# Product-key head pairs: gathered table rows are weighed in fours on GpSimd and summed on VectorE; place casts move to GpSimd

### What is the reference?

```python
q = (x @ Wq_pk).reshape(b, n, P, HEADS, DIM_KEY).transpose(2, 0, 1, 3, 4)
sim = jnp.einsum('pbnhd,pkhd->pbnhk', q, pk_keys)
scores, idx = jax.lax.top_k(sim, PK_TOPK)                      # 16 of 64 on both sides
index = idx[0][..., :, None] + NUM_KEYS * idx[1][..., None, :]
score = scores[0][..., :, None] + scores[1][..., None, :]
final_scores, pk_idx = jax.lax.top_k(score, FINAL_TOPK)        # 16 of 256 pairs
kv_scores = jax.nn.softmax(final_scores, axis=-1)
...
k = jnp.einsum('bnhk,bnhkd->bnhd', kv_scores, keys_table[ind])
v = jnp.einsum('bnhk,bnhkd->bnhd', kv_scores, values_table[ind])
# then a causal attention of the 8 heads over the sequence, and a projection
```

### What does the change do?

The ring holds 4 groups of 4 rows instead of 8 rows. GpSimd multiplies a group of 4 landed rows with their weights in place, in one instruction of 124x512; VectorE adds groups elementwise (3 additions of 124x512 for a tile), adds the two halves (one of 124x256), and TensorE turns the two remaining rows as two matmuls that add up in one bank. Three groups, 12 rows, are issued ahead of the dense steps instead of 8 rows. In g = 0 the groups stand at steps 20, 26, 32 and so on, in the others at 4, 11, 18 and so on; all stand in the order of GpSimd's and VectorE's programs. The casts of the places to floats go from VectorE to GpSimd, and the gathered tiles no longer have the value after the sixteenth: their second match_replace, and one half of a reduction, are left out.

```diff
@@ -76,9 +76,10 @@
 PAIRED = 52
 
 UNITS = [(0, 0), (0, 1), (1, 1)]
-GATHERED, PICKS, RING = 3, 16, 8
+GATHERED, PICKS, GROUP, RING, EARLY = 3, 16, 4, 4, 3
 MARKS_AT, SUMS_AT = {3: 0, 4: 1, 6: 2}, {7: 0, 8: 1, 9: 2}
 TAKEN = GATHERED * PICKS
+GROUPS = TAKEN // GROUP
 
 OWN = [2, 4, 6]
 NO = len(OWN)
...
@@ -748,12 +749,14 @@
                 @block.gpsimd
                 def _(pool):
                     link = self.chain(pool, s["step_pool"])
+                    link(pool.tensor_copy(self.PAIR_PLACE, self.PAIR_AT))
                     self.pair_keys(pool, link, following)
                     for t in range(GATHERED):
                         self.marked_keys(pool, t)
-                    self.whole_keys(pool, link)
-                    for i in range(RING):
-                        self.gather(pool, i)
+                    for t in range(GATHERED):
+                        self.whole_keys(pool, link, t)
+                    for q in range(EARLY):
+                        self.gather(pool, q)
 
             @block.tensor
             def _(pe):
@@ -2219,16 +2222,17 @@
             if t >= 2:
                 dve.wait_ge(s["candidates_ready"], t - 1)
         if step == 4:
-            if t < GATHERED:
-                dve.tensor_copy(self.SIDE_KEY[:, t], self.SIDE_AT[:, t])
-            dve.tensor_reduce(v16[:, :, 16], sides, AX.X, ALU.max).then_inc(s["sides_ranked"], 1)
+            some = slice(0, 4, 2 if t < GATHERED else 1)
+            dve.tensor_reduce(v16[:, some, 16], sides[:, some], AX.X, ALU.max).then_inc(s["sides_ranked"], 1)
             return
         for g in range(4):
             if step % 2 == 0:
                 last = dve.max(v16[:, g, 8 * r:8 * r + 8], sides[:, g])
             else:
                 if t < GATHERED and g % 2:
-                    dve.max_index(self.SIDE_AT[:, t, g // 2, 8 * r:8 * r + 8], v16[:, g, 8 * r:8 * r + 8], sides[:, g])
+                    last = dve.max_index(self.SIDE_AT[:, t, g // 2, 8 * r:8 * r + 8], v16[:, g, 8 * r:8 * r + 8], sides[:, g])
+                    if r:
+                        continue
                 last = dve.match_replace(out=sides[:, g], in_to_replace=v16[:, g, 8 * r:8 * r + 8], in_values=sides[:, g], imm_value=LOWEST)
         last.then_inc(s["rank_steps"], steps.ended("sides"))
 
@@ -2239,15 +2243,17 @@
         steps.wait(dve, "pairs")
         if step == 0:
             dve.wait_ge(s["candidates_ready"], t + 1)
-        if step == 4 and t < GATHERED:
-            dve.tensor_copy(self.PAIR_PLACE[:, t], self.PAIR_AT[:, t])
         for h in range(2):
+            gathered = t < GATHERED and h == 1
+            pairs = cand[:, h, 0:PAIRED - 2] if gathered else cand[:, h, :]
             if step % 2 == 0:
-                last = dve.max(top[:, h, 8 * r:8 * r + 8], cand[:, h, :])
+                last = dve.max(top[:, h, 8 * r:8 * r + 8], pairs)
             else:
-                if t < GATHERED and h:
-                    dve.max_index(self.PAIR_AT[:, t, 8 * r:8 * r + 8], top[:, h, 8 * r:8 * r + 8], cand[:, h, :])
-                last = dve.match_replace(out=cand[:, h, :], in_to_replace=top[:, h, 8 * r:8 * r + 8], in_values=cand[:, h, :], imm_value=LOWEST)
+                if gathered:
+                    last = dve.max_index(self.PAIR_AT[:, t, 8 * r:8 * r + 8], top[:, h, 8 * r:8 * r + 8], pairs)
+                    if r:
+                        continue
+                last = dve.match_replace(out=pairs, in_to_replace=top[:, h, 8 * r:8 * r + 8], in_values=pairs, imm_value=LOWEST)
         if step < 4:
             last.then_inc(s["rank_steps"], steps.ended("pairs"))
         else:
@@ -2275,6 +2281,7 @@
 
     def pair_keys(self, pool, link, g):
 
+        link(pool.tensor_copy(self.SIDE_KEY, self.SIDE_AT))
         a, b = self.SIDE_KEY[:, :, 0, :], self.SIDE_KEY[:, :, 1, :]
         link(pool.tensor_scalar(b, b, float(NK), float(NK * NK * g), ALU.mult, ALU.add))
         at, several = 0, lambda x, n: x.broadcast_to((P, GATHERED, n))
@@ -2291,6 +2298,7 @@
 
     def mark_picks(self, dve, t):
 
+        dve.wait_ge(self.s["step_pool"], 1)
         shape = (P, PICKS, PAIRED)
         dve.tensor_tensor(self.marks(t), self.w("places")[0:P].unsqueeze(1).broadcast_to(shape),
                           self.PAIR_PLACE[:, t].unsqueeze(2).broadcast_to(shape), ALU.is_equal).then_inc(self.s["mask_ready"], 1)
@@ -2305,29 +2313,44 @@
         dve.wait_ge(self.s["prod_ready"], t + 1)
         dve.tensor_reduce(self.KEY_SUM[:, PICKS * t:PICKS * t + PICKS], self.marks(t), AX.X, ALU.add).then_inc(self.s["ranked"], 1)
 
-    def whole_keys(self, pool, link):
-
-        pool.wait_ge(self.s["ranked"], GATHERED)
-        link(pool.tensor_copy(self.KEYS, self.KEY_SUM))
-
-    def gather(self, pool, i):
-
-        row = self.GATHER[:, i % RING, :]
-        pool.indirect_dma_start(row, None, self.dram["rows"], bass.IndirectOffsetOnAxis(ap=self.KEYS[:, i:i + 1], axis=0))\
-            .then_inc(self.table_rows_here[i % RING], 16)
-
-    def weigh_row(self, dve, g, i):
-
-        s = self.s
-        t, k = divmod(i, PICKS)
-        row, total, weight = self.GATHER[:, i % RING, :], self.WEIGHED[:, t, :], self.WEIGHT[:, t, k:k + 1]
-        dve.wait_ge(self.table_rows_here[i % RING], 16 * (TAKEN // RING * g + i // RING + 1))
-        if k == 0:
-            ins = dve.tensor_scalar(total, row, weight, None, ALU.mult)
+    def whole_keys(self, pool, link, t):
+
+        pool.wait_ge(self.s["ranked"], t + 1)
+        link(pool.tensor_copy(self.KEYS[:, PICKS * t:PICKS * t + PICKS], self.KEY_SUM[:, PICKS * t:PICKS * t + PICKS]))
+
+    def gather(self, pool, q):
+
+        for r in range(GROUP):
+            at = self.KEYS[:, GROUP * q + r:GROUP * q + r + 1]
+            pool.indirect_dma_start(self.GATHER[:, q % RING, r, :], None, self.dram["rows"], bass.IndirectOffsetOnAxis(ap=at, axis=0))\
+                .then_inc(self.table_rows_here[q % RING], 16)
+
+    def weigh_rows(self, pool, g, q):
+
+        t, k = divmod(GROUP * q, PICKS)
+        rows = self.GATHER[:, q % RING]
+        pool.wait_ge(self.table_rows_here[q % RING], 16 * GROUP * (GROUPS // RING * g + q // RING + 1))
+        pool.tensor_tensor(rows, rows, self.WEIGHT[:, t, k:k + GROUP].unsqueeze(2).broadcast_to((P, GROUP, 2 * D)), ALU.mult)\
+            .then_inc(self.s["rows_weighed"], 1)
+
+    def sum_rows(self, dve, q):
+
+        s, per = self.s, PICKS // GROUP
+        if q % per == 0:
+            return
+        dve.wait_ge(s["rows_weighed"], q + 1)
+        if q % per == 1:
+            one = self.GATHER[:, (q - 1) % RING]
         else:
-            dve.wait_ge(s["rows_weighed"], i)
-            ins = dve.scalar_tensor_tensor(total, row, weight, total, ALU.mult, ALU.add)
-        ins.then_inc(s["rows_weighed"], 1)
+            dve.wait_ge(s["rows_summed"], q - 1)
+            one = self.ROW_SUMS
+        dve.tensor_tensor(self.ROW_SUMS, one, self.GATHER[:, q % RING], ALU.add).then_inc(s["rows_summed"], 1)
+
+    def fold_rows(self, dve, q):
+
+        s, half = self.s, GROUP // 2
+        dve.wait_ge(s["rows_summed"], q)
+        dve.tensor_tensor(self.WEIGHED[:, q * GROUP // PICKS], self.ROW_SUMS[:, 0:half], self.ROW_SUMS[:, half:], ALU.add).then_inc(s["rows_summed"], 1)
 
     def cut(self, dve, link):
 
...
@@ -2595,8 +2622,9 @@
         SIDE_STEPS, PAIR_STEPS = {1: 0, 3: 1, 6: 2, 8: 3, 10: 4}, {2: 0, 5: 1, 7: 2, 9: 3, 12: 4}
         tile_at = lambda n: n // STEP if n % STEP == 0 and n // STEP < NT else None
         more = g + 1 < PKH // 2
-        weighed = lambda n: min(TAKEN, max(0, n - 3) * 4 // 7)
-        TAKEN_BY = next(n for n in range(N) if weighed(n) == TAKEN)
+        FROM, EVERY = (20, 6) if g == 0 else (4, 7)
+        group_at = lambda n: divmod(n - FROM, EVERY) if FROM <= n < FROM + EVERY * GROUPS else (GROUPS, 0)
+        SUMMED = FROM + EVERY * (GROUPS - 1) + 4
         sides = self.CW8[(g + 1) % 2]
         with self.block() as block:
             s = self.s
@@ -2629,11 +2657,13 @@
                         self.side_scores(pe, 0, sides, SIDES)
                     if n == 2:
                         self.keep(pe, 0.5, 5)
-                    if n == TAKEN_BY + 2:
-                        pe.wait_ge(s["rows_weighed"], TAKEN)
+                    if n == SUMMED + 2:
+                        pe.wait_ge(s["rows_summed"], GROUPS)
                         pe.wait_ge(s["out_done"], 2)
                         for t in range(GATHERED):
-                            last = pe.transpose(self.bank(5)[:, P * t:P * t + P], self.WEIGHED[:, t, :], self.w("ident")[0:P, 0:P])
+                            for half in range(GROUP // 2):
+                                last = pe.matmul(self.bank(5)[:, P * t:P * t + P], self.WEIGHED[:, t, half, :], self.w("ident")[0:P, 0:P],
+                                                 start=(half == 0), stop=(half == GROUP // 2 - 1))
                         last.then_inc(s["turned"], 1)
                     m = n - ahead
                     if m >= 0:
...
```

(36 more changed lines are left out.)

### What did one profiled run look like?

The page is one execution under the profiler, slowest core; times in us unless marked ns, Lnnn a source line. Parts: engine busy times, 40 slices in busy tenths (PEclk is TensorE's granted clock), DMA queues, the critical chain, the costliest instruction groups (busy, mean ns, idle before and its releaser), DMA issues. The chain is left out here.

```text
span 1720.3 us, 30268 instructions; the slowest of 8 cores (1707.2 to 1720.3 us)
## 1 busy us (share of the span) xinstructions
PE 1480.4 (86%) x8111; PEld 1020.6 (59%) x8111; DVE 1035.3 (60%) x3487; ACT 692.6 (40%) x1329; POOL 379.2 (22%) x542
## 2 busy tenths in 40 slices
PE   7988999899996788988668988998898998778787
PEld 4656567675576555566554565565565656565655
DVE  5656743555346555334768977977986775443534
ACT  3245452225531255423324544445444553333232
POOL 2100001000011000000248635824743740000200
PEclk9999998999998999888979998999999999998988
DMA  6300000000002300000011212222131211000000
GB/s 173 90 1 1 1 1 1 1 1 1 1 1 69 123 2 2 1 1 1 2 45 45 79 58 69 70 72 66 35 110 30 54 27 57 13 12 13 1 1 3
DMA packets 28795, 57.36 MB, mean 33 GB/s; under 512 B 14648, under 2 KB 18488, under 8 KB 27096
## 3 DMA queue, kind: packets, MB, share of 16 engines
q1 hardware_dynamic: 13272, 42.94, 8.1%
q0 software_dynamic: 15360, 12.49, 3.1%
HBM read 50.36 MB, written 0.10 MB: 29 GB/s over the span
## 5 line engine op out<-in xcount | busy, mean ns | idle before, releaser
L469 PE MATMUL psum<-nothing_bf,ident_bf 124*124 124x248 bf16 x2324 | 306.1, 292 | 68.5 <-PEq L454 52.9
L2651 PE MATMUL psum<-hidden,tables 128*128 128x372 f32 x768 | 316.4, 497 | 27.5 <-issue 14.0
L469 PEld LDWEIGHTS psum<-nothing_bf,ident_bf 124*124 124x124 bf16 x2324 | 279.4, 149 | 87.5 <-issue 83.9
L2316 POOL DMA_INDIRECT gathered_rows<-in_rows,picked_keys x192 | 248.9, 1296 | 96.3 <-issue 41.0
L2661 ACT ACTIVATE hidden<-psum 128x372 f32<-128x372 f32 x384 | 183.1, 481 | 196.7 <-PE psum L2624 147.1
L2624 PE MATMUL psum<-score_parts,pair_of_keys 128*128 128x372 f32 x384 | 236.6, 618 | 7.8 <-PEq L454 7.8
L2704 DVE SCALAR_TENSOR_TENSOR hidden<-psum,hidden 128x372 f32<-128x372 f32 x384 | 202.4, 535 | 37.8 <-ACT hidden L2661 16.5
L2651 PEld LDWEIGHTS psum<-hidden,tables 128*128 128x128 f32 x768 | 132.2, 193 | 106.2 <-issue 77.9
L1030 POOL TENSOR_TENSOR probs_t_of_part<-probs_t_of_part,weights_shared 124x124 f32<-124x124 f32 x48 | 23.5, 495 | 382.9 <-ACT probs_t_of_part L956 369.2
L2624 PEld LDWEIGHTS psum<-score_parts,pair_of_keys 128*128 128x128 f32 x384 | 74.8, 196 | 54.1 <-issue 11.0
L463 ACT ACT_TABLE_LOAD x47 | 60.3, 1283 | 94.5 <-PEq L454 94.4
(11 more groups left out here) (577 smaller groups left out, 2571.3 us busy)
## 6 DMA issues: line engine op xcount, KB each, us to landing
tables<-in_tables SPq DMA_DIRECT2D x8, 2048.0 KB, 8.4
windows<-in_x SPq DMA_DIRECT2D x12, 504.0 KB
score_parts<-score_parts SPq DMA_DIRECT2D x48, 93.0 KB
gathered_rows<-in_rows,picked_keys POOLq DMA_INDIRECT x192
layer_weights<-in_layers SPq DMA_DIRECT2D x5, 480.0 KB, 4.3
tables<-in_pack_late SPq DMA_DIRECT2D x1, 1872.0 KB, 7.9
weights_own<-in_pack_own SPq DMA_DIRECT2D x1, 1718.0 KB, 11.0
expert_hidden<-in_mixture SPq DMA_DIRECT2D x1, 1152.0 KB, 12.8
```

What stands on the lines that cost most here:

```text
L469: pe.matmul(self.bank(bank)[0:P, 0:2 * P], self.identb[:, :], self.still[:, :], start=True, stop=True)
L2316: pool.indirect_dma_start(row, None, self.dram["rows"], bass.IndirectOffsetOnAxis(ap=self.KEYS[:, i:i + 1], axis=0))\
L2651: pe.matmul(KV(u), self.TABLES[u // 2][:, 128 * c:128 * c + 128], PK(m), start=(c == 0), stop=(c == NC - 1)).then_inc(s["pv_ready"], 1)
```

### How fast was the old version?

| | us |
|---|---|
| three runs, median | 1739.67 |
| three runs, lowest and highest | 1717.96, 1747.51 |
| profiled execution, its time | 1722.28 |
| profiled execution, span of its slowest core | 1720.3 |
| PE busy | 1480.4 (86%) |
| DVE busy | 1035.3 (60%) |
| ACT busy | 692.6 (40%) |
| POOL busy | 379.2 (22%) |
| granted clock, mean of the span, by core | 0.936 to 0.942 |

### Did it help?

Run time went up by 4.6%.

| | us |
|---|---|
| after, four runs, median | 1804.82 |
| after, lowest and highest | 1799.07, 1838.90 |
| before, four runs, median | 1733.43 |
| ratio after to before | 1.0465, 95% interval 1.0422 to 1.0509 |
| profiled execution after: its time, span of its slowest core | 1806.03, 1804.1 |

The account below looks back on a forecast made before the run. The prediction took GpSimd to replace VectorE as pacemaker of the dense-step stages. Its terms, some 15 + 3 x 8 + 12, made about 50 us more; it gave 1778 us, between 1738 and 1812.

Parts of the forecast that it names:

- the sign: Whole kernel: slower by over 2% given chance 0.65, within 2% 0.27, faster by over 2% 0.08.
- the pacemaker: Stages of dense steps: GpSimd needs 7.5 to 8.5 us a group against 7 us for seven steps, 5.5 in the last stage.
- Costs of instructions on GpSimd and VectorE: GpSimd: a load every 1.56 us, a 512-column weighing about 1.25; VectorE: additions 0.6 us for 512 columns, 0.35 for 256.
- VectorE's gain: Stages where VectorE is the bound: 8 to 10 us gained each, at most 30 in all, from weighings leaving VectorE.
- The opposite outcome: If GpSimd runs far enough ahead that VectorE never waits: 25 to 30 us gained less 12, about 1715 us.
- The first stage: Stage with all 48 loads inside: 101 us of GpSimd work in order, so 12 to 18 us more.
- The gaps: Before each of the last three stages: four more loads, 6.2 us, put it off by about 4 us, 12 in all.
- The last three stages: Each later stage of dense steps: 5 to 12 us more, VectorE's gain already set off; 8 each in the sum.

### Why the prediction had the sign and half the size

**What was said and what happened.** The forecast had the kernel slower because weighing on GpSimd makes that engine the pacemaker of the stages of dense steps, and because four more loads ahead of a stage delay it: 50 us in sum. The change measured is 4.65% (4.22 to 5.09), with 84 us between the two profiled spans.

**The main cause** is that GpSimd's in-order queue of loads, weighings and candidates became what the dense steps wait for: in the four stages VectorE waited for GpSimd for 71.7 us where it had waited for 10.0. Two parts of the change make it so, and runs took each away. With eight rows issued ahead instead of twelve the kernel took 1749.66 us instead of 1804.82. With the weighing cut to one column of 128 it took 1776.68. With both, VectorE's waits for GpSimd fell to 31 us, and the four stages came back from 438.4 to 383.9 us and the gaps from 170.3 to 150.8, against 372.6 and 151.4 before. The casts and the missing seventeenth values have no part in it: with these alone the kernel took 1716.17 us, ratio 0.9972 (0.9930 to 1.0014).

**Costs of instructions on GpSimd and VectorE: right.** Loads stayed near the 1.56 us that were put for one (1.29 us and 0.30 idle). A weighing of 512 columns was put at 1.25 us and took 1.04; a sum at 0.6 and took 0.69; the half sum at 0.35 and took 0.41. The Trainium skill, page "GPSIMD Engine Reference", section 3.1 "Elementwise — side-by-side cycle accounting", gives 4497 ns for an addition of two fp32 operands of 2048 elements on GpSimd and 2293 on VectorE; scaled to 512 elements that is an estimate of 1.12 and 0.57 us, and the trace is near it for GpSimd's multiplication (1.04) and shows a little more for VectorE's addition (0.69).

**VectorE's gain: too large, and added up wrongly.** It was put at 8 to 10 us a stage, though its own terms, 16 less 6 and 2 more, make 12. Measured, VectorE's busy time fell by 7.3, 6.8, 6.0 and 4.8 us in the four stages. The stages did not become shorter by it, as VectorE stood waiting instead. The opposite outcome, a gain of 25 to 30 us if VectorE never waited for GpSimd, lacked its condition from the first stage on: 23.8 us of such waits there, against 2.8 before.

**The first stage: its size right.** 12 to 18 us were expected, from GpSimd's 101 us of work in order, and it grew from 100.0 to 118.1; GpSimd ended its last load 99.9 us into the stage. That is partly luck: 8 us of these were waits for VectorE, which the forecast had at nothing.

**The gaps: mis-sized.** 4 us each were expected, because the queue had some 3 us to spare before the stage; they grew by 6.8, 7.2 and 4.9 us, 18.9 in all, against 12 (by 6.6, 6.9 and 6.5 as means of the eight cores). Four loads take 6.4 us. Between the loads before the last three stages and their first dense step nothing was left that hid them: with eight rows ahead the gaps were back at 50.3.

**The last three stages: the step that failed.** 5 to 12 us each were forecast and 8 each used in the sum, by comparing the work of a group, 7.5 to 8.5 us, with the time of seven steps and setting VectorE's gain off against it. They grew by 13.5, 17.0 and 17.2 us, 47.7 instead of 24. The gain was set off although, on the forecast's own account, VectorE no longer set the pace. Without that, its figures give 9 x 1.5 = 13.5 us for the nine groups that issue loads in the second and in the third stage and 9 x 2 = 18 in the last. That this is near the measured growth is partly luck too: it was a balance of loads over a stage, and it took no account of where an engine waits. Up to its last load of these stages, 75 to 83 us, GpSimd waited for VectorE for 10 to 13 us. Three groups ahead in a ring of four mean that the fourth group takes the last place, and the fifth needs the sum of the first two, which stands behind step 14 on VectorE. In the second stage GpSimd had finished weighing at 1073.2 and issued its next load at 1082.3 us, 9.2 us idle; behind the four loads stood the candidates, for which VectorE then waited 7.7 us. With that sum five steps earlier, and nothing else, the kernel took 1786.70 us, and these three stages shrank by 12.8 us together. With eight rows ahead the idle time was 1.5 us and they shrank by 25.0 even though each took in four more loads. That the rest of these 25 us comes from the loads no longer standing ahead of candidates and first steps is argued from the timeline, not separated by a run.

**TensorE's turning of the rows: a term put at nothing.** The forecast priced GpSimd and VectorE only. The two remaining rows of each tile are turned by matmuls that add up, six of them where three transposes stood; TensorE was held for 1.4 us instead of 0.3 and waited another 0.6 for the last half sum, in every stage. The final 15 steps of the last three stages took 14.1 to 14.4 us in every kernel with groups and 12.1 to 12.2 before. That is about 2 us a stage, 8 of the 65.8, read from the timeline; no run took it away alone.

**A wait is not a cost by itself.** With the candidates put ahead of the group that delayed them, the 7.7 us wait went and VectorE waited for weighed rows instead: 14.8 us in all where it had been 18.8, and a time (1800.83 us, ratio 1.0468, 1.0404 to 1.0531) that can't be told from the changed kernel. And the kernel before had a wait at a full ring as long as that of 9.2 us: in its second stage GpSimd stood 10.9 us before a load, yet VectorE's waits for candidates were 3.5 us in all:

```profile
POOL gathered_rows L2316 <- DVE weighed_rows L2326: 11.4, 3, 10.9
```

(us in total, times, longest.) That wait was over 6.3 us after the stage's first cut, and the first candidates were there 18 us after it. The wait of 9.2 us was over 16.3 us after the first cut, with four loads behind it, and the first candidates came after 24.

**The clock: left out of the forecast, and not separated.** The granted clock in the four stages was 0.96, 0.95, 0.98 and 1.00 before and 0.87, 0.91, 0.89 and 0.88 after. In the last stage after the change VectorE's wait of 3.3 us at 1419.5 us ended with this on TensorE:

```profile
1420.39 0.79 PE L2681 MATMUL psum<-hidden,tables 128*128 128x372 f32 x2
...
1424.13 1.58 PE L2681 MATMUL psum<-hidden,tables 128*128 128x372 f32 x2 [2.79 <-DVE hidden L2738]
...
1425.82 1.44 PE L2681 MATMUL psum<-hidden,tables 128*128 128x372 f32 x2
...
1428.92 1.44 PE L2681 MATMUL psum<-hidden,tables 128*128 128x372 f32 x2
...
1430.37 0.79 PE L2681 MATMUL psum<-hidden,tables 128*128 128x372 f32 x2
```

Four steps took 6.2 us where four at full clock take 3.2, so this wait of 3 us cost about 3 us more. In that stage TensorE was busy for 78.6 of 82.7 us before and for 88.8 of 99.9 after: 10 of the 17.2 us by which it grew are longer busy time, and the turning of the rows explains 1 of them. With eight rows ahead the clock of this stage was 0.94, and with one column weighed besides 0.96, with TensorE busy for 81.0 of 84.1 us: it came back as the waits went. So it looks like a consequence of the waits that adds to their price; no run held it fixed. The Trainium skill, page "TensorE: Matmul & The Clock Gate", section "What's actually happening", has two levels, 1.2 and 2.4 GHz, set by how busy the engine has recently been; the durations here, 1.44 and 0.79 us for the same two matmuls, agree.

**The time given.** 1778 us lies 56 us above the profiled 1722.28 and only 38 above the median of 1739.67. As a change on that median the forecast was 2.2%, less than its own sum of 50 us. The measured time, 1804.82 us, lies within the stated range; as the range reaches from 1738 to 1812 us, that says little of the reasoning.

### What carries over to other kernels?

When work moves to an engine that is busy for a fifth of the time, lay out its queue of the stage in order, beside the step at which the other engine needs or frees each thing; a comparison of totals gave half of the loss of the last three stages here. Price the change on every engine that it touches: six matmuls in place of three transposes cost about 2 us a stage. Count ring places against the earliest release: prefetching three groups of a ring of four left the loader idle for 9 us until a sum that stood at step 14. And work issued ahead in the stage before is only free as long as that queue ends before the barrier: four loads of 1.6 us put three stages off by 6 us each.

### What did the runs show of the hardware?

In these traces GpSimd is held while it issues an indirect load of 124 rows: 1.29 us at the median of every kernel, and 0.27 to 0.31 us between two in a row, whether the ring had 8 or 16 rows. A multiplication of 124x512 in fp32 on GpSimd cost 1.04 us, less than one such issue of a single row for each partition. The Trainium skill, page "DMA: Bandwidth & Descriptors", section "SWDGE vs HWDGE vs iDMA", says that a core of GpSimd computes the descriptors of these loads in software, which fits; the traces show only the time.

A wait of TensorE was not always followed by the lower clock. With eight rows ahead, a longer wait in the last stage ended at full speed:

```profile
1418.67 0.79 PE L2681 MATMUL psum<-hidden,tables 128*128 128x372 f32 x2
...
1422.75 0.86 PE L2681 MATMUL psum<-hidden,tables 128*128 128x372 f32 x2 [3.12 <-DVE hidden L2739]
...
1423.62 0.79 PE L2681 MATMUL psum<-hidden,tables 128*128 128x372 f32 x2
```

3.1 us idle here, 2.8 us idle there with four steps at half speed behind it: the price of a stall of this length can't be read from its length alone.
